# Eight-core layer: the value product of queries 1024 to 2047 by keys 0 to 1023 as seven block products instead of eight

## The edit

The product for query blocks 2 and 3 and key tiles 0 to 7 is taken as a 2 by 2 block product in the Strassen-Winograd form: seven products T of four feature tiles each, 12 matmuls a group. Key tiles 8 and up are still multiplied directly, at the end of groups T of steps 1, 4 and 6, and in four groups D. Sixteen exponential tiles and sixteen V tiles are also stored as f32 (`est`, `vfst`); in slots 1405 to 1620 eight units of four tiles are loaded (`qtld`), summed on VectorE (`qtsum`), split by ScalarE and GpSimd (`qthi`, `qtlo`) and stored (`qtst`); `tld` brings the operands of a step back in transfers of 1024 KB. Partial results are combined by `tsum` on VectorE and `tx` on GpSimd. The groups before O's block c = 0 keep their order and plan; the last 500 slots spread the new groups evenly up to the same slot 2040.

```diff
--- before.py
+++ after.py
-for _c in range(4):
+for _c in range(2):
     for _dt in range(ND):
         GROUPS.append(("O", _c, _dt))
+for _s in range(7):
+    for _jj in range(4):
+        if _s == 5:
+            GROUPS.append(("D", 3, _jj))
+        GROUPS.append(("T", _s, _jj))
 GIDX = {g: q for q, g in enumerate(GROUPS)}
 KIDX = {}
...
+E_TILES = tuple(range(12, 20)) + tuple(range(24, 32))
+TLOADS = [(0, "P", 12), (1, "P", 16), (2, "X", 2), (2, "W", 2), (3, "W", 0), (3, "X", 0),
+          (4, "X", 3), (5, "W", 1), (5, "X", 1), (6, "W", 3), (6, "P", 28)]
+T_VSIDE = {2: 3, 3: 4, 5: 7, 6: 9}
+T_PSIDE = {0: 0, 1: 1, 2: 2, 3: 5, 4: 6, 5: 8, 6: 10}
...
+def t_direct(kind, s, jj):
+    if kind == "D":
+        return 3, 4 + jj
+    if s in (1, 4):
+        return 2, jj + (4 if s == 4 else 0)
+    return (3, jj) if s == 6 else None
...
+def ev_tile(g):
+    kind, a, b = g
+    if kind == "O" and a == 1:
+        return b
+    if kind == "D" or (kind == "T" and a == 5):
+        return 16 + b
+    if kind == "T" and a in (1, 4, 6):
+        return {1: 8, 4: 12, 6: 20}[a] + b
+    return None
+
...
+def q_unit(n):
+    return exp_at(39) + 20 + 27 * n
...
+    for n in range(8):
+        t = q_unit(n)
+        sp.append((t, "qtld", n))
+        for i in range(4):
+            m, tc = 4 * n + i, t + 8.25 + 4.5 * i
+            dve.append((tc, "qtsum", m))
+            act.append((tc + 2, "qthi", m))
+            pool.append((tc + 3.5, "qtlo", m))
+            sp.append((tc + 6.5, "qtst", m))
+    for l, (s, kind, i) in enumerate(TLOADS):
+        if l < 4:
+            t = gend(*(("V", 13, 3), ("O", 0, 7), ("O", 1, 7), ("O", 1, 7))[l]) + 1 + 0.01 * l
+        else:
+            t = gend("T", TLOADS[l - 4][0], 3) + 1 + 0.01 * l
...
-            elif a == 0:
+            elif kind == "O" and a == 0:
                 w.wait_ge(a_oz, n)
             else:
-                w.wait_ge(v_o, n - ND)
+                if kind == "T" and a == 0:
+                    w.wait_ge(a_t, TILES + b + 1)
+                if kind == "T" and a in (2, 3, 5):
+                    w.wait_ge(v_t, TILES + n_t(a, b))
...
+                    direct = t_direct(kind, a, b)
+                    if kind == "T":
+                        lp = T_PSIDE[a]
+                        w.wait_ge(d_tl[(lp + 1) % 4], Q_LANDED + 16 * (lp // 4 + 1))
+                        if a in T_VSIDE:
+                            lv = T_VSIDE[a]
+                            w.wait_ge(d_tl[(lv + 1) % 4], Q_LANDED + 16 * (lv // 4 + 1))
+                        for kt in range(4):
+                            for h, l in PAIRS:
+                                cols = slice(b * 128, b * 128 + 128)
+                                if a in T_VSIDE:
+                                    left = VR[(lv + 1) % 4][:, kt, h, cols]
+                                elif a == 0:
+                                    left = VT[kt][:, h, cols]
+                                elif a == 1:
+                                    left = VT[4 + kt][:, h, cols]
+                                else:
+                                    left = VT[4 + kt][:, h, CW + b * 128:CW + b * 128 + 128]
+                                last = direct is None and kt == 3 and (h, l) == (1, 0)
+                                i = tensor.matmul(ps[:], left, VR[(lp + 1) % 4][:, kt, l, :],
+                                                  start=(kt == 0 and (h, l) == (0, 0)), stop=last)
+                                if last:
+                                    i.then_inc(p_a, 1)
+                                yield
+                    if direct is not None:
+                        c, dt = direct
+                        for j in range(8, 4 * c + 4):
+                            m = PPOS[PIDX[c, j]]
+                            w.wait_ge(d_p[m % 8], 16 * (m // 8 + 1))
+                            w.wait_ge(a_v, vout(j, dt // 4))
+                            w.wait_ge(g_v, vout(j, dt // 4))
+                            lo = CW - width(j, c)
+                            for h, l in PAIRS:
+                                last = j == 4 * c + 3 and (h, l) == (1, 0)
+                                i = tensor.matmul(ps[:, lo:CW], VT[j][:, h, dt * 128:dt * 128 + 128],
+                                                  PP[m][:, l, 0:CW - lo],
+                                                  start=(kind == "D" and j == 8 and (h, l) == (0, 0)), stop=last)
+                                if last:
+                                    i.then_inc(p_a, 1)
...
+        def qthi(m):
+            n, i = divmod(m, 4)
+            t = T_TILE[n // 4][i]
+            w.wait_ge(v_qt, TILES + m + 1)
+            for r in range(4):
+                w.wait_ge(d_pst[r], 16 * 10)
...
+            scalar.activation(QO[t][:, 0, :], QI[t][:], AF.Copy).then_inc(a_qt, 1)
...
+        def tev(jj):
+            q = GIDX["T", 0, jj]
+            w.wait_ge(v_rz, 1)
+            w.wait_ge(d_qts, Q_LANDED + 512)
+            w.wait_ge(p_a, q + 1)
+            scalar.activation(TX[jj][:], PB[att_bank(q)][:], AF.Identity, scale=RZ[:]).then_inc(a_t, 1)
...
+                w.wait_ge(d_vf[(v - 1) % 2], Q_LANDED + 16 * ((v - 3) // 2 + 1))
...
+        def qtsum(m):
+            n, i = divmod(m, 4)
+            w.wait_ge(v_qt, TILES + m)
+            if i == 0:
+                w.wait_ge(d_qt, Q_LANDED + 64 * (n + 1))
+            if n < 4:
+                x11, x12, x21, x22 = QI
+                if i == 0:
+                    ins = vector.tensor_tensor(x22[:], x22[:], x21[:], ALU.subtract)
+                elif i == 1:
+                    ins = vector.tensor_tensor(x21[:], x21[:], x11[:], ALU.subtract)
+                elif i == 2:
+                    ins = vector.tensor_tensor(x11[:], x11[:], x22[:], ALU.add)
+                else:
...
+        def tsum(s, jj):
+            q = GIDX["T", s, jj]
+            w.wait_ge(a_t, TILES + jj + 1)
+            w.wait_ge(p_a, q + 1)
+            if s == 2:
+                w.wait_ge(g_tx, TILES + jj + 1)
+                out = TX[jj]
+            elif s == 3:
+                w.wait_ge(v_t, TILES + n_t(2, jj))
+                out = TY[jj]
+            else:
+                w.wait_ge(v_t, TILES + n_t(3, jj))
+                out = TX[jj]
+            vector.scalar_tensor_tensor(out[:], PB[att_bank(q)][:], RZ[:], TX[jj][:], ALU.mult,
+                                        ALU.add).then_inc(v_t, 1)
+
...
+        def oev(g):
+            q, f = GIDX[g], ev_tile(g)
             w.wait_ge(v_rz, 1)
-            f = HFR[(u - ND) % 5]
-            if c >= 2:
-                w.wait_ge((v_ht, g_ht)[dt % 2], (u - 16) // 2 + 1)
-            else:
-                w.wait_ge(d_hf[(u - ND) % 5], 16 * ((u - ND) // 5 + 1))
+            if f >= 8:
+                w.wait_ge(g_tx, TILES + f - 8 + 1)
+            else:
+                w.wait_ge(d_hf[f % 5], 16 * (f // 5 + 1))
+            if EV_FIRST[f] != g:
+                w.wait_ge(v_o, N_O[EV_FIRST[f]])
             w.wait_ge(p_a, q + 1)
-            vector.scalar_tensor_tensor(f[:], PB[att_bank(q)][:], RZ[:], f[:], ALU.mult,
+            vector.scalar_tensor_tensor(HFR[f % 5][:], PB[att_bank(q)][:], RZ[:], HFR[f % 5][:], ALU.mult,
                                         ALU.add).then_inc(v_o, 1)
...
+        def qtlo(m):
+            t = T_TILE[m // 16][m % 4]
+            w.wait_ge(a_qt, TILES + m + 1)
+            gpsimd.tensor_tensor(QO[t][:, 1, :], QI[t][:], QO[t][:, 0, :], ALU.subtract).then_inc(g_qt, 1)
+
+        def tx(f):
+            jj = f % 4
+            w.wait_ge((v_ht, g_ht)[f % 2], (f - 8) // 2 + 1)
+            if f < 12:
+                w.wait_ge(a_t, TILES + jj + 1)
+            elif f < 20:
+                w.wait_ge(v_t, TILES + n_t(3, jj))
+            else:
+                w.wait_ge(v_t, TILES + n_t(5, jj))
+            part = (TX, TY, TY, TX)[f // 4 - 2][jj]
+            gpsimd.tensor_tensor(HFR[f % 5][:], HFR[f % 5][:], part[:], ALU.add).then_inc(g_tx, 1)
...
+        def est(m):
+            w.wait_ge(a_ex, m + 1)
+            sync.dma_start(out=hE_h[m], in_=SIN[m % 4][:]).then_inc(d_est[m % 4], 16)
+
+        def vfst(u, jj):
+            j, h = v_out(u, jj)
+            v = n_vo(u, jj)
+            w.wait_ge(v_v, v)
+            sync.dma_start(out=hV_h[h, j], in_=VF[(v - 1) % 2][:]).then_inc(d_vf[(v - 1) % 2], 16)
...
+        def qtld(n):
+            if n == 0:
+                w.wait_ge(g_pl, NSG)
+                for r in range(4):
+                    w.wait_ge(d_est[r], XN_LANDED + 64)
+            elif n == 4:
+                for r in range(2):
+                    w.wait_ge(d_vf[r], Q_LANDED + 128)
+            w.wait_ge(v_qt, TILES + 4 * n)
+            w.wait_ge(g_qt, TILES + 4 * n)
+            i = n % 4
+            if n < 4:
+                src = [hE_h[12 + i], hE_h[16 + i], hE_h[24 + i], hE_h[28 + i]]
+            else:
+                src = [hV_h[0, i], hV_h[1, i], hV_h[0, 4 + i], hV_h[1, 4 + i]]
+            for t in range(4):
```

(179 more changed lines are left out.)

43 lines of the change are left out of this document (30 added, 13 removed).

## The computation

```python
xn = layernorm(x)
q, k, v = xn @ Wq + bq, xn @ Wk + bk, xn @ Wv + bv
s = where(causal, q @ k.T / 32, -1e30)
e = exp(s - max(s))                  # over queries and keys
attn = (e / sum(e)) @ v
h = layernorm(xn) * gamma + beta
y = silu(h @ dequant(fc1) + b1)
ffn = xn + 0.5 * (y @ dequant(fc2) + b2)
out = x + attn + ffn
```

## Where the time went without the edit

| | before |
|---|---|
| median of 3 runs | 1689.21 us (1687.12 to 1690.69) |
| the profiled execution's own time | 1688.99 us |
| its span, slowest core | 1687.5 us (cores 1682.8 to 1687.5) |
| granted TensorE clock | 0.996 to 0.998 of full speed |
| TensorE (PE) busy | 1658.2 us, 98%, 7932 matmuls |
| VectorE (DVE) busy | 1341.7 us, 80% |
| GpSimd (POOL) busy | 1102.8 us, 65% |
| ScalarE (ACT) busy | 947.8 us, 56% |
| chain that ended last | PE 88%, DVE 3%, DMA 3%, issue 2% |
| DMA | 272.57 MB, mean 162 GB/s |

### One profiled run, no edit

One profiled execution on the slowest core, in us unless ns is written; L12 is line 12 of the kernel. 1 busy time (PEld: TensorE's weight loads), 2 busy tenths in 40 slices (PEclk: granted clock), 3 DMA queues, 4 the chain that ended last, 5 costly groups with the idle time before them and its releaser, 6 DMA issues.

```text
span 1687.5 us, 32312 instructions; the slowest of 8 cores (1682.8 to 1687.5 us)
## 1 busy us (share of the span) xinstructions
PE 1658.2 (98%) x7932; PEld 771.5 (46%) x7932; DVE 1341.7 (80%) x1894; ACT 947.8 (56%) x1490; POOL 1102.8 (65%) x903
## 2 busy tenths in 40 slices
PE   7999999999999999999999999999999999999998
PEld 3444444454444444444444444444445444444443
DVE  6979998887777998888886777877776876777675
ACT  5466776666655554555554578888545333333333
POOL 0537776776666897666665678978775555555555
PEclk9999999999999999999999999999999999999999
DMA  9357655566647443435447556556417534432213
GB/s 281 106 161 237 200 178 184 169 201 218 205 157 237 140 152 116 137 124 172 158 145 248 173 195 216 184 166 201 159 51 205 184 96 149 129 100 75 88 63 101
DMA packets 139283, 272.57 MB, mean 162 GB/s; under 512 B 16224, under 2 KB 23392, under 8 KB 139104
## 3 DMA queue, kind: packets, MB, share of 16 engines
q1 hardware_dynamic: 139104, 270.50, 50.9%
HBM read 186.55 MB, written 83.89 MB: 160 GB/s over the span
## 4 chain that ended last, share of the span: by engine, by line
PE 88%; DVE 3%; DMA 3%; issue 2%; SPq 1%; ACT 1%; POOL 1%; DVEq 0%; ACTq 0%; POOLq 0%
PE PB L851 13%; PE PB L853 12%; PE PB L842 12%; PE PB L843 12%; PE PB L977 10%; PE PB L916 9%; PE PB L929 9%; PE PB L959 8%; DMA WS<-wqk 1%; DVE YP L1502 1%; PE PB L762 1%; SPq L1938 1%; PE PB L778 1%; DMA XNAT<-x 0%; DMA Q<-hq 0%
## 5 line engine op out<-in xcount | busy, mean ns | idle before, releaser
L1812 POOL TENSOR_TENSOR ACC<-ACC,TMP 128x512 f32<-128x512 f32 x510 | 658.8, 1293 | 417.9 <-ACT TMP L1118 383.8
L1502 DVE SCALAR_TENSOR_TENSOR YP<-PB,CST,YP 128x512 f32<-128x512 f32 x896 | 669.1, 747 | 167.0 <-PE PB L843 126.8
L1118 ACT ACTIVATE TMP<-PB,CST 128x512 f32<-128x512 f32 x494 | 338.2, 685 | 569.3 <-PE PB L853 565.5
L1519 DVE SCALAR_TENSOR_TENSOR ACC<-PB,CST,ACC 128x512 f32<-128x512 f32 x514 | 383.3, 746 | 142.9 <-PE PB L853 126.6
L851 PE MATMUL PB<-Y,Q 128*128 128x512 bf16 x1024 | 388.1, 379 | 5.9 <-DVE YP L1502 5.7
L842 PE MATMUL PB<-H,Q 128*128 128x512 bf16 x1024 | 388.6, 380 | 3.4 <-DMA Q<-hq 2.1
L843 PE MATMUL PB<-H,Q 128*128 128x512 bf16 x1024 | 388.8, 380 | 0.0
L853 PE MATMUL PB<-Y,Q 128*128 128x512 bf16 x1024 | 388.1, 379 | 0.0
L977 PE MATMUL PB<-PP,VT 128*128 128x512 bf16 (+2 forms) x960 | 265.4, 347 | 0.0
L929 PE MATMUL PB<-XC,BT 128*128 128x512 bf16 (+3 forms) x960 | 263.5, 347 | 0.0
L916 PE MATMUL PB<-XC,NW 128*128 128x512 bf16 x768 | 244.7, 381 | 0.0
(11 more groups left out here) (132 smaller groups left out, 1500.1 us busy)
## 6 DMA issues: line engine op xcount, KB each, us to landing
Q<-hq SPq DMA_DIRECT2D x192, 256.0 KB, 3.4
QST<-q SPq DMA_DIRECT2D x64, 512.0 KB, 5.7
hq<-Q SPq DMA_DIRECT2D x64, 256.0 KB, 2.8
VR<-hW SPq DMA_DIRECT2D x14, 1024.0 KB, 7.6
XNAT<-x SPq DMA_DIRECT2D x16, 512.0 KB, 8.4
hD<-DO SPq DMA_DIRECT2D x32, 256.0 KB, 2.8
VR<-hD SPq DMA_DIRECT2D x8, 1024.0 KB, 8.7
WS<-wqk SPq DMA_DIRECT2D x14, 512.0 KB, 15.9
```

Of the source, the lines that this page charges most:

```text
L1118: scalar.activation(TMP[u % 4][:], PB[ffn_bank(n)][:], AF.Identity, scale=sc).then_inc(a_f2, 1)
L1502: vector.scalar_tensor_tensor(YP[K % 2][:], PB[ffn_bank(n)][:], S1[:, k * 8 + g:k * 8 + g + 1], YP[K % 2][:], ALU.mult, ALU.add).then_inc( ...
L1519: vector.scalar_tensor_tensor(ACC[:, g, :], PB[ffn_bank(n)][:], sc, ACC[:, g, :], ALU.mult, ALU.add).then_inc(v_f2, 1)
L1812: gpsimd.tensor_tensor(ACC[:, g, :], ACC[:, g, :], TMP[u % 4][:], ALU.add).then_inc(g_acc, 1)
```

## On the chip

Run time went up by 1.3%.

The changed kernel takes 1712.38 us against 1688.75 us before (medians of 4 runs each; the ratio is 1.0133, 95% interval 1.0119 to 1.0147). It is 1.3% slower where 0.6% faster was forecast. The profiled execution took 1710.02 us, its span is 1708.5 us; granted clocks are 0.991 to 0.994. One of its four executions took 1981.7 us, with one die's granted clock at 0.83 to 0.84, and the ratio leaves such executions out.

What follows compares the result with a forecast made beforehand. The prediction took TensorE to bound the kernel where the change acts. From 1689.2 us it took 10.4 us for removed matmuls and added 1 us for added work: 1679.8 us, 8 in 10 between 1677 and 1685.

Steps and rivals of the forecast that it cites:

- TensorE bounds the kernel here: From 1450 us on, TensorE is busy for the whole of each stretch, VectorE 36.07 and GpSimd 28.01 of 50 us.
- 48 full matmuls of 0.22 us leave its path: In the changed product, 384 matmuls go and 336 come, taking about 10.4 us off the path that sets the end.
- the end would not change: After the last matmul nothing should change, since the plan still ends its groups at slot 2040; no time added.
- 32 MB more meet a DMA share of 0.23 to 0.38: About 30 MB of added transfers meet a DMA share of 0.23 to 0.38; the sum gives them no time.
- the added work on VectorE and GpSimd costs about 1 us: Off TensorE's path, 36 us of VectorE and 62 us of GpSimd work cost TensorE 0.7% over 160 us, 1.1 us.
- the last one: At the unit loads, one 2.7 us stall is shorter than the banks' four 0.74 us slots, so little loss is expected.
- the rival: Late unit loads hold VectorE, the FFN's five banks fill; 8 stalls of 1.5 us and more end near 1693; slower: 0.05.

Runs made afterwards that it cites:

- the first four experiments: Changed kernel with more lead, per-tile store waits, units 1 to 7 not loaded, or transfers only: ratios 1.0077, 1.0163, 1.0073, 1.0060 to the kernel before.

## Looking back

### Why the prediction was wrong

The forecast was 1679.8 us, within 1677 to 1685; the changed kernel took 1712.4 us against 1688.75 us before. The main cause of the slowdown is that the operands of the seven products are made on too short a lead: a unit's 1024 KB is loaded only after the previous unit has been split, and VectorE's first sum stands 8.25 slots (6 us) behind that load. VectorE waited 29.6 us for the eight loads, the evictions behind the sums came late, and TensorE stood. With 14.25 slots instead, the units 33 slots apart instead of 27 and nothing taken out, that wait was 2.4 us on the same core and the longest core of the first die came down from 1708.5 to 1690.4 us. With the old spacing, all sums and splits, and only seven of the eight unit loads left out, the longest core of the first die took 1691.0 us, so it was the wait for the loads and not the added work; with all transfers made and only the sums and splits left out it took 1689.4 us, so the traffic costs little outside the burst. The second cause is a burst: one unit's load, the stores of the unit before it and a 1024 KB load of the next product step were put where an FFN block ends, and one weight tile then held TensorE for 10.9 us. Moving that unit, the two after it and the 1024 KB load, and nothing else (the stores stayed in the burst), took the ratio to the kernel before from 1.013 to 1.007; moving them and giving the lead took it to 0.996 (0.992 to 1.000). The two overlap: VectorE's longest wait for a unit load, 10.7 us, fell into the burst, so the gains of 18 and 12 us on the first die don't add up; both together gave some 25 us.

Point by point:

- That TensorE bounds the kernel here, and that 48 full matmuls of 0.22 us leave its path (10.4 us): right. The count fell by 48, and from 1400 to 1680 us, where the new products run, TensorE was busy throughout. The saving was there and was outweighed.
- That the end would not change and that 32 MB more meet a DMA share of 0.23 to 0.38: the first held; the second was read from stretches after 1450 us. The units run from 1190 to 1390 us, where the kernel before already had 0.65 in 1300 to 1350 us. This step failed.
- That the added work on VectorE and GpSimd costs about 1 us, since TensorE was kept busy at 82% and 73% elsewhere: right as far as work goes. With the lead and the burst mended, VectorE was busy 45.69 of 50 us in 1200 to 1250 us and TensorE lost nothing there. But it priced busy time, and the cost was idle time of an engine that stood before a wait.
- The step that failed most is the last one, on the rival: "One stall of 2.7 us is shorter than the four slots of 0.74 us that the banks allow". The rival was named with the right mechanism and too small a size, in that sentence and in its own price of 1693 us, 19 us short: I took a landing of 8.7 us once and set the 2.7 us that it is late against the 3.0 us of the banks. The eight waits averaged 3.7 us, with one of 10.7; ScalarE was held in the same moments (21.2 us, one wait of 12.8), so that the two engines that free the banks stood together; and the next unit's load was in turn issued late, because GpSimd's split came late.
- Not in the sum at all: the clock. From 1200 to 1350 us it was 0.97, 0.97 and 0.90. It was at 0.50 for 3.4 us twice, after waits of TensorE for VectorE, and for 10.2 us once, in and after the long wait for the weight tile. TensorE was at work for 10.0 of these 17 us, so by these figures it lost about 5 us, an estimate. TensorE did 48 matmuls less (10.3 us) and was busy only 1.1 us less, so of the 9 us between, some 5 went into the lower clock; the other 4 are not accounted for. Idle time cost more than its own length.

The kernel before makes the operands of its earlier products in the same pattern (8 units of 4 tiles), with the load up to 16 slots before the first sum, and VectorE waited for those loads once, for 3.7 us in all. That row was in the trace: it doesn't price 8.25 slots, but it shows how much more lead the same pattern had been given.

The Trainium skill (DMA: Bandwidth & Descriptors, "Rules for kernel authors") says to issue a DMA early and to wait on its semaphore late. The trace agrees, with the number that the lead is worth here: 15 to 18 us on the first die for 6 slots more (the longer spacing included).

What stays open is how the burst's wait divides. With seven of the unit loads left out and the 1024 KB load and the stores in place, TensorE still waited 8.8 us for the weight tile; with both loads moved and only the stores in place, 3.7 us. This points to the 1024 KB load as the heavier one, but it was not moved alone. Nor was the 5.6 us tracked down that remains with both causes mended; the DMA queue of that kernel still issued three of the new 256 KB stores between 1289.7 and 1300.8 us, ahead of that wait (1305.0 to 1310.6 us).

### What to carry to other kernels

Before adding a load, sum and store cycle to engines that work through fixed lists, compare its lead with the landing time of the same size in the stretch where it will run, not with the run's median, and add the engine that must free the buffer; a list's slack has to cover the worst landing and not the mean. When a schedule has a burst (the end of a block, where accumulators are stored and reloaded), no new large transfer belongs within it. And when a change that removes matmuls makes the kernel slower, windows over TensorE's busy time show in one view whether the new products or their preparation cost.

### What the runs showed of the hardware

In the burst the DMA engines of the changed kernel were busy almost without a break. Windows of 5 us of its slowest core:

```profile
1320.00:1325.00 5.00, 0.34 (x5) 0.16 (x3) 0.00 (x0) 0.00 (x0) 0.00 (x0) 0.97 0.97 276
1325.00:1330.00 5.00, 0.00 (x0) 0.00 (x0) 0.69 (x2) 0.00 (x0) 0.00 (x0) 0.50 1.03 357
1330.00:1335.00 5.00, 3.32 (x8) 1.02 (x9) 4.31 (x8) 1.41 (x2) 2.27 (x2) 0.51 1.00 358
1335.00:1340.00 5.00, 5.00 (x24) 2.25 (x23) 4.83 (x7) 3.74 (x6) 4.05 (x3) 1.00 0.72 222
```

They moved 357 and 358 GB/s there. The Trainium skill (HBM Reference, "Specifications (TRN2)") gives about 358 GB/s as a core's share of the memory when both cores of a pair stream, and these two windows agree. In slices of 0.6 us the same burst reached 416 GB/s, so it is no ceiling at every moment. Core 0 moved 307 to 323 GB/s in the 15 us of its own burst (1310 to 1325 us, DMA share 0.98 to 1.03), so busy DMA engines don't always move as much.

The same rows show the clock: TensorE did nothing from 1320.3 to 1331.2 us, the granted clock fell to 0.50 (1.2 GHz), and it was still 0.51 while the first eight matmuls took 3.32 us, 0.41 us each, against 0.22 before and after. A stall of 10.9 us was followed by some 1.6 us more (3.32 us less 8 by 0.215) at the lower level. The clock also fell after shorter waits. Before the first of the two windows below TensorE had waited 3.2 us for an eviction, up to 1231.3 us; before the second it had waited 2.3 us up to 1274.9 and 2.3 us up to 1280.0 us:

```profile
1232.50:1235.90 3.40, 3.40 (x10) 1.17 (x8) 3.40 (x7) 1.53 (x3) 3.40 (x3) 0.50 0.20 77
1280.30:1283.70 3.40, 3.40 (x11) 1.25 (x9) 2.09 (x4) 1.66 (x4) 1.93 (x2) 0.50 0.25 78
```

On the chip of the first four experiments the second die's granted clock was 0.984 to 0.986 with more lead, against 0.994 to 0.995 on the first, and its cores took 1698.4 to 1706.2 us against 1685.0 to 1690.4. For the kernel before the dies stood at 0.987 to 0.993 and 0.996 to 0.998. On core 5, with more lead, the granted clock was 0.81 from 1152 to 1157, 1179.5 to 1184.5 and 1206 to 1210.5 us, and 1.00 from 1160 to 1165 and from 1212 to 1217 us. Why the changed kernels lose more on that die isn't settled.
